# Convolution input laid out with features in rows by the host, and a new order of the first loads on two queues

## The chip, the cores and the metric

The kernel runs on one core of one Trainium2 chip. The metric is the device time of one execution in microseconds (us). PE is the matrix engine (TensorE), DVE VectorE, ACT ScalarE, POOL GpSimd, SP SyncE; SP and ACT can each issue loads into a queue of their own.

## What is computed

A tower for 64 clips of 125 frames with 256 features: a strided convolution with a layer norm, an attention block, and a feed-forward block with a dense path (attention and a gated unit) and a sparse path (two of eight experts per token). The change touches only the first step; of the reference, cut to this step:

```python
B, L, D = hidden_states.shape            # 64, 125, 256
pad_len = -L % STRIDE                    # one row of zeros behind the 125
xb = hidden_states.reshape(B, L // STRIDE, STRIDE, D)
x = jnp.einsum('btki,oik->bto', xb, conv_w) + conv_b
x = x + xb.mean(axis=2)                  # then a layer norm with gamma, beta
...
h = h + attention(layernorm(h))          # 16 heads
h = h + dense_path(layernorm(h)) + sparse_path(layernorm(h))
```

With the zero row a clip has 63 output tokens, each from a pair of frames, that is from 512 numbers.

## The kernel before

**Tiling.** Eight clips form a group (G = 8 groups). A clip has a slot of 64 rows of which 63 are tokens, two slots fill the 128 partitions, and a group has T = 4 such tiles. A tile of the input holds, per token, the 512 numbers of its pair of frames (`x_in`, 128 x 4 x 512). The convolution is a product over 512 features in XC = 4 chunks of 128: the input with features in partitions is the stationary side, `convw` the moving one, and the mean of the two frames is folded into `convw` by four DVE instructions (an identity times 0.5 is added to it).

**Phases.** In the first phase every engine has its own instruction stream, written out by hand and tied to the others by counting semaphores. `pipeline` runs `half(0, None)`, then a loop of seven passes `half(g + 1, g)`, then `half(None, 7)`. A pass works on two groups at once: the first attention of group `ga` and the second attention and feed-forward of group `gb`. In the second phase a loop over 72 tiles runs the experts, then the results are joined and stored.

**The input's path on PE.** `turn_x` transposes `x_in` with 16 matmuls against the identity into four PSUM banks, at the beginning of `half`; ACT and DVE copy two banks each into `xT`, which shares its place with `hidT` of the feed-forward; `conv` multiplies tile by tile and is called for one tile at a time between the steps of the second attention of the other group. `conv_rows` on DVE adds the bias from `rowv` and, after the fourth tile, starts the layer norm. At a loop boundary the last PE work of a pass is `route` (the router's product), the next is `turn_x`, then `score(1, gb, 0)`: two matmuls that write the mask, and sixteen records with the masked keys `kM` that POOL has made, then `values`.

**The loads.** SP issues all of them in one queue: the identity and small tables first (semaphore `s_w[0]`, 96), then the input of group 0, then `convw`, the attention weights, the router, the feed-forward weights. `load_x` makes four DMAs per group: for each of the two slots one of 62 token rows, and one for the odd last frame. The rows that no load writes are cleared by POOL at the start, and SP waits for this. In the loop SP loads group g + 2 when the transposes of group g + 1 have been done, and saves `y`. PE and ACT start by waiting for `s_w[0]` and for nine steps of `s_setup`, among them DVE's clearing of the value tiles `v`.

Of the kernel before, what the change touches and what calls it, by code (L numbers as in the profile page):

```python
# [12 lines left out]
P = 128  # L13
# [35 lines left out]
def program(nc, x, rows, cols, ident_in, mask_in, lower_in, before_in, marks_in, own_in, conv_w, attn_w, w1_in, w3_in, w2_in,  # L49
            router_in, ew13_in, ew2_in, out):  # L50
    ctx = ExitStack()
    with ctx:
# [36 lines left out]
        x_in = s1("x_in", [P, T, 2 * D])  # L89
# [38 lines left out]
        xT = hidT = s1("xT", [P, XC, GT])  # L128
# [67 lines left out]
        names = ("x pad const setup fold xt_ps xt_a xt_v conv order_a order_b var vare rstd n hbo nT_ps nT_a "  # L196
# [6 lines left out]
        (s_x, s_pad, s_const, s_setup, s_fold, s_xt_ps, s_xt_a, s_xt_v, s_conv, s_order_a, s_order_b, s_var, s_vare,  # L203
# [80 lines left out]
        def _(sp):  # L284
            def load_x(g):
                for s in range(2):
                    src = x[g, :, s]
                    sp.dma_start(x_in[SLOT * s:SLOT * s + TOK - 1, :, :],
                                 src[:, 0:L - 1, :].rearrange("j (t k) i -> t j (k i)", k=2)).then_inc(s_x, 16)
                    sp.dma_start(x_in[SLOT * s + TOK - 1:SLOT * s + TOK, :, 0:D],  # L290
                                 src[:, L - 1:L, :].rearrange("j t i -> t j i")).then_inc(s_x, 16)
# [5 lines left out]
            sp.dma_start(ident[:], ident_in).then_inc(s_w[0], 16)  # L297
            sp.dma_start(mask[:], mask_in).then_inc(s_w[0], 16)
            sp.dma_start(lower[:], lower_in).then_inc(s_w[0], 16)
            sp.dma_start(colv[:], cols).then_inc(s_w[0], 16)  # L300
            sp.dma_start(rowv[:], rows).then_inc(s_w[0], 16)
            sp.dma_start(own[:], own_in).then_inc(s_w[0], 16)
            sp.sem_inc(s_yst, PRIME)
            sp.wait_ge(s_pad, 2)
            load_x(0)
            sp.dma_start(convw[:], conv_w).then_inc(s_w[1], 16)
            sp.dma_start(attnw[:], attn_w).then_inc(s_w[2], 16)
            sp.dma_start(router[:], router_in).then_inc(s_w[2], 16)
# [399 lines left out]
        def _(pe):  # L708
# [849 lines left out]
```

## Time and profile before

| | us |
|---|---|
| runs before: lowest, median, highest | 1400.17, 1404.16, 1404.39 |
| the profiled execution | 1401.67 |
| its span, first to last instruction | 1399.7 |
| PE busy in the span | 1178.8 |
| DVE, ACT, POOL busy | 734.7, 449.9, 388.7 |
| mean granted PE clock, as a share of full speed | 0.934 |

The profile is of one execution. A page shows it as a whole; windows show each engine's busy time in a stretch; the timeline shows merged instructions in order of time, with the idle time ahead of each and what ended it. Matmuls are recorded in parts, so that sixteen matmuls on 256 columns stand as x32.

### The profile page before, as it was taken

How to read it: one execution, taken by the hardware profiler on the slowest of the kernel's cores; microseconds unless marked ns; L12 is line 12 of the kernel's file. 1: busy time of each engine (PE TensorE's matmuls, PEld its weight loads, DVE VectorE, ACT ScalarE, POOL GpSimd, SP SyncE). 2: the span in 40 equal slices, each digit the busy share in tenths (PEclk: the TensorE clock that was granted, in tenths of full speed). 3: DMA queues.
4: the chain of work that ended last, by engine and by line, in shares of the span. 5: the costliest groups of instructions: out<-in, count | busy, mean ns of one | idle time of the engine just before them, and what ended most of it. 6: DMA issues, size and time to landing. Idle time of an engine off the chain costs nothing.

```text
span 1399.7 us, 23599 instructions
## 1 busy us (share of the span) xinstructions
PE 1178.8 (84%) x7680; PEld 901.7 (64%) x7681; DVE 734.7 (52%) x1782; ACT 449.9 (32%) x947; POOL 388.7 (28%) x428
## 2 busy tenths in 40 slices
PE   0587799989997998999899979989995989999940
PEld 0465667767775776676677757766774867777730
DVE  2342564375347435644753474356445256666647
ACT  0142332333232323323332323233232334444432
POOL 0041140214023220403140232214031633344333
PEclk9787999999999999999999999999996999999985
DMA  5300000100010000000000100000030323333337
GB/s 132 130 2 4 27 28 5 30 18 31 1 46 0 32 16 30 20 12 28 19 31 1 46 0 32 16 1 16 16 126 26 125 73 104 110 109 107 116 136 238
DMA packets 38482, 71.50 MB, mean 51 GB/s; under 512 B 5757, under 2 KB 28160, under 8 KB 36480
## 3 DMA queue, kind: packets, MB, share of 16 engines
q1 hardware_dynamic: 27552, 48.68, 11.1%
q0 software_dynamic: 6672, 17.45, 3.3%
q10 hardware_dynamic: 4176, 4.13, 0.9%
q8 instruction: 70, 1.15, 0.3%
q14 instruction: 12, 0.10, 0.0%
HBM read 43.81 MB, written 27.48 MB: 51 GB/s over the span
## 4 chain that ended last, share of the span: by engine, by line
PE 67%; DVE 13%; issue 7%; ACT 6%; POOL 3%; DMA 2%; SPq 1%; DVEq 0%; ACTq 0%; POOLq 0%
PE ps L715 19%; PE ps L880 6%; PE ps L818 5%; PE ps L801 4%; PE ps L871 4%; PE ps L833 4%; PE ps L873 4%; PE ps L872 4%; PE ps L1041 4%; PE ps L721 3%; DMA x_in<-in_x 2%; PE ps L792 2%; PE ps L1018 2%; PE ps L1020 2%; PE ps L1019 2%
## 5 line engine op out<-in xcount | busy, mean ns | idle before, releaser
L1165 DVE SCALAR_TENSOR_TENSOR gate<-gate,ps 128x512 f32<-128x512 f32 x64 | 44.0, 688 | 180.9 <-ACT gate L574 180.9
L402 POOL TENSOR_TENSOR vare<-mv,epsv 128x4 f32<-128x4 f32 x24 | 4.8, 201 | 475.7 <-DVE mv L1117 475.7
L715 PE MATMUL ps<-nT,attnw 128*128 128x512 f32 x256 | 124.7, 639 | 6.4 <-ACT nT L540 6.4
L535 ACT ACTIVATE pT<-ps 128x512 f32<-128x512 f32 x128 | 76.5, 597 | 166.5 <-PE ps L818 166.5
L880 PE MATMUL ps<-w,xT 128*128 128x256 f32 x512 | 124.0, 385 | 0.4 <-DVE xT L1169 0.4
L421 POOL TENSOR_TENSOR kM<-kT,colv 128x512 f32<-128x512 f32 x64 | 66.0, 1042 | 201.4 <-PE ps L801 92.3
L1136 DVE TENSOR_REDUCE mx<-ps 128x16 f32<-128x1024 f32 x64 | 78.2, 1222 | 72.8 <-PE ps L801 72.8
L871 PE MATMUL ps<-hdT,w 128*128 128x512 f32 x256 | 109.3, 427 | 7.0 <-DVE hdT_low L1368 4.1
L818 PE MATMUL ps<-ident,probs 128*128 128x128 f32 x512 | 83.3, 286 | 30.3 <-ACT pT L535 12.4
L528 ACT ACTIVATE probs<-scores 128x1024 f32<-128x1024 f32 x64 | 67.7, 1057 | 126.3 <-DVE scores L1138 126.3
L880 PEld LDWEIGHTS ps<-w,xT 128*128 128x128 f32 x512 | 94.2, 190 | 14.4 <-DVE xT L1169 0.8
L872 PE MATMUL ps<-hdT_low,w 128*128 128x512 f32 x256 | 101.7, 397 | 0.0
L873 PE MATMUL ps<-hdT,w_low 128*128 128x512 f32 x256 | 101.6, 397 | 0.0
L833 PEld LDWEIGHTS ps<-v,pT 128*64 128x64 f32 x2048 | 70.8, 139 | 36.6 <-issue 19.9
L833 PE MATMUL ps<-v,pT 128*64 128x34 f32 x2048 | 84.1, 228 | 12.0 <-DVE o L1148 8.7
L715 PEld LDWEIGHTS ps<-nT,attnw 128*128 128x128 f32 x256 | 51.1, 205 | 65.8 <-issue 56.1
L818 PEld LDWEIGHTS ps<-ident,probs 128*128 128x128 f32 x512 | 56.5, 142 | 53.1 <-ACT probs L528 17.8
L574 ACT ACTIVATE gate<-ps 128x512 f32<-128x512 f32 x64 | 38.1, 595 | 156.6 <-PE ps L873 156.6
L1041 PE MATMUL ps<-wd,mhidT 128*128 x288 | 79.4, 398 | 10.1 <-ACT mhidT L664 6.3
L502 POOL DMA_INDIRECT back<-z,target x72 | 71.6, 995 | 38.8 <-ACT z L658 19.6
L1138 DVE TENSOR_TENSOR scores<-ps,mx 128x1024 f32<-128x1024 f32 x64 | 78.4, 1224 | 2.8
L801 PEld LDWEIGHTS ps<-kM,qE 64*128 64x128 f32 x1024 | 63.6, 191 | 24.1 <-issue 23.7
(162 smaller groups left out, 2354.8 us busy)
## 6 DMA issues: line engine op xcount, KB each, us to landing
m<-sent SPq DMA_DIRECT2D x72, 130.0 KB, 2.1
zg<-back SPq DMA_DIRECT2D x8, 1024.0 KB, 6.3
x_in<-in_x SPq DMA_DIRECT2D x16, 496.0 KB
wu_whole<-in_ew SPq DMA_DIRECT2D x1, 4096.0 KB, 13.5
my<-y_mid SPq DMA_DIRECT2D x32, 128.0 KB, 2.4
out<-my ACTq DMA_DIRECT2D x16, 252.0 KB
y_mid<-y SPq DMA_DIRECT2D x7, 512.0 KB, 3.0
attnw<-in_attn_w SPq DMA_DIRECT2D x1, 2048.0 KB, 12.9
```

The source lines that it names most:

```text
L535: act.activation(pT[:, c, :], ps[:, 2, :], ACT.Copy).then_inc(s_pT_a, 1)
L715: mm = pe.matmul(dst, left(c), right(c), start=(c == 0), stop=(c == chunks - 1))
L801: mm = pe.matmul(to, qE[a][rows, c, 2 * j + s, :, :], kM[rows, j % 2, c, s, :, :], start=False, stop=True, skip_group_check=True)
L818: mm = pe.transpose(ps[:, 2, P * x:P * x + P], probs[:, C * RR * u + x, :, :], ident[:])
L833: mm = pe.matmul(ps[SLOT * e:SLOT * e + SLOT, 3, at:at + 2 * VW], pT[:, u, P * x + SLOT * e:P * x + SLOT * e + SLOT], v[a][:, j, head(c, r ...
L871: pe.matmul(to, high, hdT[:, k, :], start=(k == 0), stop=False)
L872: pe.matmul(to, high, hdT_low[:, k, :], start=False, stop=False)
L873: mm = pe.matmul(to, low, hdT[:, k, :], start=False, stop=(k == C - 1))
L880: mm = pe.matmul(ps[:, 6 + j // 2, D * (j % 2):D * (j % 2) + D], hidT[:, i % 4, P * j:P * j + P], w2[:, i, :], start=(i == 0 and j % 2 == ...
L1041: mm = pe.matmul(ps[:, 6 + r, 0:D], mhidT[:, r, c, :], wd[:, bass.ds(e, 1), c, :].rearrange("p e i -> p (e i)"), start=(c == 0), stop=(c = ...
L1136: link("ab"[a], g, dve.tensor_reduce(mx[:, j % 2, :], by_head, AX, ALU.max))
L1138: dve.tensor_tensor(scores[:].rearrange("p x s k -> p (x s) k"), by_head, mx[:, j % 2, :].unsqueeze(2).broadcast_to([P, H, SLOT]), ALU.sub ...
```

## The change

The host now makes the layout: `turned` fills the slots with zeros behind each clip and puts the features of a tile in rows, so that tile j of group g is 128 rows (features of a chunk) of 4 x 128 numbers (chunks by tokens). The kernel loads these tiles straight into `xT`, one DMA and one semaphore `s_x[j]` per tile, and multiplies with them. `turn_x`, the copies to `xT` and POOL's clearing of `x_in` are gone; `xT` has the place that `x_in` had, `hidT` its own. What `turn_x` waited for (`s_k`, `s_lgs`, `s_rt`) is now waited for in `conv`, at tiles 0 and 2.

The early loads stand in a new order: SP issues the input first, then `mask`, `cols`, `rowv` and the rest; ACT issues identity, `convw`, attention weights and router. Each engine waits later and for less: PE for the identity (and for seven steps of `s_setup` before its first score), ACT for `s_setup` before the first queries, DVE folds `convw` first and waits for `rowv` before the first `conv_rows`. POOL clears the value tiles.

```diff
-        x_in = s1("x_in", [P, T, 2 * D])
+        xT = s1("xT", [P, T, XC, P])
...
-        xT = hidT = s1("xT", [P, XC, GT])
+        hidT = s1("hidT", [P, XC, GT])
...
             def load_x(g):
-                for s in range(2):
-                    src = x[g, :, s]
-                    sp.dma_start(x_in[SLOT * s:SLOT * s + TOK - 1, :, :],
-                                 src[:, 0:L - 1, :].rearrange("j (t k) i -> t j (k i)", k=2)).then_inc(s_x, 16)
-                    sp.dma_start(x_in[SLOT * s + TOK - 1:SLOT * s + TOK, :, 0:D],
-                                 src[:, L - 1:L, :].rearrange("j t i -> t j i")).then_inc(s_x, 16)
+                for j in range(T):
+                    sp.dma_start(xT[:, j, :, :], x[g, :, j, :, :]).then_inc(s_x[j], 16)
...
-            sp.wait_ge(s_xt_ps, XC)
+            sp.wait_ge(s_conv, T)
             load_x(1)
             with sp.Fori(0, G - 2) as g:
-                sp.wait_ge(s_xt_ps, g * XC + 2 * XC)
+                sp.wait_ge(s_conv, g * T + 2 * T)
                 load_x(g + 2)
...
         @block.gpsimd
-            pool.memset(x_in[:, 0:2, :], 0.0).then_inc(s_pad, 1)
-            pool.memset(x_in[:, 2:4, :], 0.0).then_inc(s_pad, 1)
...
+            for a in range(2):
+                pool.memset(v[a][:], 0.0).then_inc(s_setup, 1)
             pool.wait_ge(s_const, 2)
-            pool.wait_ge(s_w[0], 96)
+            pool.wait_ge(s_w[0], 32)
+            pool.wait_ge(s_row, 48)
...
         @block.scalar
             def half(ga, gb):
-                if A:
-                    for c in range(0, XC, 2):
-                        act.wait_ge(s_xt_ps, ga * XC + c + 1)
-                        act.activation(xT[:, c, :], ps[:, 4 + c, :], ACT.Copy).then_inc(s_xt_a, 1)
...
         @block.tensor
-            def turn_x(g):
-                pe.wait_ge(s_x, g * 64 + 64)
-                if not isinstance(g, int):
-                    pe.wait_ge(s_k, g * 4)
-                    pe.wait_ge(s_lgs, g)
-                if not isinstance(g, int):
-
-                    pe.wait_ge(s_rt, PRIME + (g - 1) * 2)
-                turn(x_in, 4, s_xt_ps, XC)
-
-            def conv(g, tiles_of):
-                if isinstance(g, int):
-                    pe.wait_ge(s_fold, 1)
-                pe.wait_ge(s_xt_a, g * 2 + 2)
-                pe.wait_ge(s_xt_v, g * 2 + 2)
-                for j in tiles_of:
-                    project(ps[:, 4 + j, 0:D], lambda c: xT[:, c, P * j:P * j + P], lambda c: convw[:, c, :], XC)\
-                        .then_inc(s_conv, 1)
+            def conv(g, j):
+                if isinstance(g, int):
+                    pe.wait_ge(s_fold, 1)
+                elif j == 0:
+                    pe.wait_ge(s_k, g * 4)
+                    pe.wait_ge(s_lgs, g)
+                elif j == 2:
+
+                    pe.wait_ge(s_rt, PRIME + (g - 1) * 2)
+                pe.wait_ge(s_x[j], g * 16 + 16)
+                project(ps[:, 4 + j, 0:D], lambda c: xT[:, j, c, :], lambda c: convw[:, c, :], XC).then_inc(s_conv, 1)
...
             def half(ga, gb):
-                if A:
-                    turn_x(ga)
                 if Bh:
                     score(1, gb, 0)
                     values(1, gb)
...
         @block.vector
             def half(ga, gb):
-                if A:
-                    for c in range(1, XC, 2):
-                        dve.wait_ge(s_xt_ps, ga * XC + c + 1)
-                        dve.tensor_copy(xT[:, c, :], ps[:, 4 + c, :]).then_inc(s_xt_v, 1)
                 if Bh:
                     before(1, gb, 0)
+                if not Bh:
+                    dve.wait_ge(s_row, 48)
...
+    def turned(x):
+
+        slots = np.zeros((G, T, 2, SLOT, 2 * C, P), np.float32)
+        slots.reshape(G, T, 2, 2 * SLOT, D)[:, :, :, 0:L] = np.asarray(x).reshape(G, T, 2, L, D)
+        return slots.reshape(G, T, P, XC, P).transpose(0, 4, 1, 3, 2)
```

SP's instructions at the program's start, before (the names in brackets are the semaphores that an instruction waits for):

```order
L297 DMA ident<-in_ident 128x128
L298 DMA mask<-in_mask 128x64
L299 DMA lower<-in_lower 128x64
L300 DMA colv<-in_cols 128x8
L301 DMA rowv<-in_rows 128x2048
L302 DMA own<-in_own 128x5
L288 DMA x_in<-in_x 62x4x512 [waits s_pad]
L290 DMA x_in<-in_x 1x4x256
L288 DMA x_in<-in_x 62x4x512
L290 DMA x_in<-in_x 1x4x256
L306 DMA convw<-in_conv_w 128x1024
L307 DMA attnw<-in_attn_w 128x4096
```

The same place on SP after the change:

```order
L289 DMA xT<-in_x 128x512 x4
L297 DMA mask<-in_mask 128x64
L298 DMA colv<-in_cols 128x8
L299 DMA rowv<-in_rows 128x2048
L300 DMA lower<-in_lower 128x64
L301 DMA own<-in_own 128x5
L303 DMA w_whole<-in_w 128x2048 x2
```

The input has come to the front and is four loads of one kind; identity, convolution and attention weights have left this queue. On ACT the program's start is now:

```order
L517 DMA ident<-in_ident 128x128
L518 DMA convw<-in_conv_w 128x1024
L519 DMA attnw<-in_attn_w 128x4096
L520 DMA router<-in_router 128x16
L536 ACT_TABLE_LOAD
L536 ACTIVATE nT<-ps 128x512 [waits s_nT_ps] x2
```

ACT had no loads here before; its first instruction that computes was a copy to `xT`. PE at a pass's beginning, from the loop's branch to the first convolution tile (ISA and REGISTER_ALU rows work out semaphore values), before:

```order
L231 UNCONDITIONAL_BRANCH
L231 ISA
L727 REGISTER_ALU [waits s_x]
L731 ISA [waits s_lgs,s_k]
L721 MATMUL ps<-ident,x_in 128x128 [waits s_rt]
L721 MATMUL ps<-ident,x_in 128x128 x15
L781 ISA
L792 MATMUL ps<-maskr,identr 128x512 [waits s_q]
L792 MATMUL ps<-maskr,identr 128x512
L793 ISA
L801 MATMUL ps<-kM,qE 128x2x64 [waits s_km]
```

And after the change:

```order
L233 UNCONDITIONAL_BRANCH
L233 ISA
L778 MATMUL ps<-maskr,identr 128x512 [waits s_q]
L778 MATMUL ps<-maskr,identr 128x512
L779 ISA
L787 MATMUL ps<-kM,qE 128x2x64 [waits s_km]
L787 MATMUL ps<-kM,qE 128x2x64 x7
L708 MATMUL ps<-attnw,nT 128x256 x8
L721 ISA
L726 ISA [waits s_lgs,s_k]
L708 MATMUL ps<-convw,xT 128x256 [waits s_x0]
```

The scores stand first in the pass, and the wait for the router's softmax (`s_lgs`) has moved behind the values, to the first convolution tile.

## Rows read from the trace of the kernel before

**Rows 1.** The page: busy us, share of the span and instructions of each engine.
```profile
PE 1178.8 (84%) x7680; PEld 901.7 (64%) x7681; DVE 734.7 (52%) x1782; ACT 449.9 (32%) x947; POOL 388.7 (28%) x428
```

**Rows 2.** Windows: the stage's us, busy us by engine, granted clock, DMA, GB/s.
```profile
0.00:42.20 42.20, 3.65 (x16) 3.29 (x17) 11.21 (x20) 2.37 (x3) 2.14 (x9) 1.00 0.60 179
...
262.20:390.70 128.50, 119.19 (x834) 91.57 (x834) 67.64 (x140) 40.60 (x73) 31.64 (x31) 0.96 0.07 21
```

**Rows 3.** Timeline of the start: begin, us, engine, line, instruction, idle before and its releaser.
```profile
10.36 11.47 SPq L290 DMA_DIRECT2D x_in<-in_x  x1
...
21.87 0.45 SPq L306 DMA_DIRECT2D convw<-in_conv_w  x1
...
37.72 3.65 PE L721 MATMUL ps<-ident,x_in 128*128 128x128 f32 x16 [37.72 <-DMA x_in<-in_x]
38.56 0.90 DVE L1097 SCALAR_TENSOR_TENSOR convw<-ident,convw 128x128 f32<-128x128 f32 x4 [26.44 <-DMA convw<-in_conv_w]
...
42.24 9.55 PE L715 MATMUL ps<-convw,xT 128*128 128x256 f32 x32 [0.87 <-DVE xT L1330]
46.03 0.42 DVE L1190 TENSOR_TENSOR h<-ps,rowv 128x256 f32<-128x256 f32 x1 [3.94 <-PE ps L715]
...
50.11 0.42 DVE L1190 TENSOR_TENSOR h<-ps,rowv 128x256 f32<-128x256 f32 x1 [1.30 <-PE ps L715]
51.83 0.42 DVE L1190 TENSOR_TENSOR h<-ps,rowv 128x256 f32<-128x256 f32 x1 [1.30 <-PE ps L715]
```

**Rows 4.** Windows of 2 us in the start; the last two columns are DMA and GB/s.
```profile
14.00:16.00 2.00, 0.00 (x0) 0.00 (x0) 0.00 (x0) 0.00 (x0) 0.00 (x0) 1.00 0.13 42
...
30.00:32.00 2.00, 0.00 (x0) 0.00 (x0) 0.00 (x0) 0.00 (x0) 0.00 (x0) 1.00 0.97 215
...
38.00:40.00 2.00, 2.00 (x11) 2.00 (x10) 1.20 (x5) 1.08 (x1) 0.00 (x0) 1.00 1.02 426
```

**Rows 5.** Timeline at the second loop boundary, where the second of seven passes begins.
```profile
259.91 2.04 POOL L421 TENSOR_TENSOR kM<-kT,colv 128x512 f32<-128x512 f32 x2 [0.67 <-DVE kT L1160]
...
262.22 3.58 PE L721 MATMUL ps<-ident,x_in 128*128 128x128 f32 x16 [1.53 <-issue]
262.47 2.35 POOL L440 TENSOR_TENSOR y<-h,n 128x1024 f32<-128x1024 f32 x1 [0.52 <-DMA y_mid<-y]
...
265.54 0.72 PE L792 MATMUL ps<-maskr,identr 128*128 128x512 f32 x2
265.83 0.69 DVE L1330 COPY xT<-ps 128x512 f32<-128x512 f32 x1 [0.92 <-PE ps L721]
...
267.40 1.22 DVE L1136 TENSOR_REDUCE mx<-ps 128x16 f32<-128x1024 f32 x1 [0.88 <-PE ps L801]
...
270.97 2.50 ACT L559 ACTIVATE v<-ps 64x512 f32<-64x512 f32 x4
...
273.61 0.63 PE L818 MATMUL ps<-ident,probs 128*128 128x128 f32 x4 [0.88 <-ACT v L559]
```

**Rows 6.** DMA issues of the first 60 us: KB each, us to landing.
```profile
rowv<-in_rows SPq DMA_DIRECT2D x1, 1024.0 KB, 4.9
```

**Rows 7.** Timeline of the start: the first matmul that needs attention weights.
```profile
66.87 9.17 PE L715 MATMUL ps<-nT,attnw 128*128 128x512 f32 x16 [0.69 <-ACT nT L540]
```

**Rows 8.** Timeline at the first and the last of the seven boundaries.
```profile
132.79 1.97 PE L721 MATMUL ps<-ident,x_in 128*128 128x128 f32 x16 [0.70 <-DVE lg L1230]
...
134.51 0.70 PE L792 MATMUL ps<-maskr,identr 128*128 128x512 f32 x2
...
907.38 3.56 PE L721 MATMUL ps<-ident,x_in 128*128 128x128 f32 x16 [1.40 <-DVE lg L1230]
...
910.70 0.71 PE L792 MATMUL ps<-maskr,identr 128*128 128x512 f32 x2
```

**Rows 9.** Windows behind two boundaries; the third column from the right is the granted clock.
```profile
264.00:265.00 1.00, 1.00 (x6) 1.00 (x5) 0.69 (x1) 0.00 (x0) 0.82 (x1) 0.50 0.00 0
650.00:652.00 2.00, 2.00 (x18) 1.81 (x17) 0.88 (x2) 1.20 (x2) 1.81 (x1) 1.00 0.04 8
```

More of the change, by code:

```diff
@@ L195, in program @@
         s_w = [sem(f"s_w{i}") for i in range(4)]
-        names = ("x pad const setup fold xt_ps xt_a xt_v conv order_a order_b var vare rstd n hbo nT_ps nT_a "
+        s_ident, s_row = sem("s_ident"), sem("s_row")
+        s_x = [sem(f"s_x{j}") for j in range(T)]
+        names = ("const setup fold conv order_a order_b var vare rstd n hbo nT_ps nT_a "
                  "q_ps k_ps q k km v_ps v0 v1 s_ps s_sub p pT_ps pT_a pv o oT_ps oT_a wo ss msq rms rt "
@@ L295, in save_b @@
                 sp.dma_start(y_mid[g].rearrange("j p i -> p j i"), y[:]).then_inc(s_yst, 16)
-            sp.dma_start(ident[:], ident_in).then_inc(s_w[0], 16)
+            load_x(0)
+            sp.sem_inc(s_yst, PRIME)
             sp.dma_start(mask[:], mask_in).then_inc(s_w[0], 16)
-            sp.dma_start(lower[:], lower_in).then_inc(s_w[0], 16)
             sp.dma_start(colv[:], cols).then_inc(s_w[0], 16)
[L301 to L308, printed above, removed]
+            sp.dma_start(rowv[:], rows).then_inc(s_row, 16)
+            sp.dma_start(lower[:], lower_in).then_inc(s_row, 16)
+            sp.dma_start(own[:], own_in).then_inc(s_row, 16)
             for i, w in enumerate((w1_in, w3_in)):
@@ L522, in _ @@
         def _(act):
-            act.wait_ge(s_w[0], 96)
-            act.wait_ge(s_setup, 9)
+            act.dma_start(ident[:], ident_in).then_inc(s_ident, 16)
+            act.dma_start(convw[:], conv_w).then_inc(s_w[1], 16)
+            act.dma_start(attnw[:], attn_w).then_inc(s_w[2], 16)
+            act.dma_start(router[:], router_in).then_inc(s_w[2], 16)
             def exps(a, g, j):
@@ L948, in half @@
                     turn(hd, 4, s_hdT_ps)
+                if not Bh:
+                    pe.wait_ge(s_setup, 7)
                 if A:
@@ L1099, in _ @@
             fold.then_inc(s_fold, 1)
+            dve.memset(chosen[:], 0.0).then_inc(s_setup, 1)
+            dve.wait_ge(s_setup, 3)
+            for a in range(2):
+                for s in range(2):
+                    ins = dve.memset(v[a][SLOT * s:SLOT * s + SLOT, :, :, s, HD:VW], 1.0)
+            ins.then_inc(s_setup, 1)
+            dve.tensor_copy(identr[:], ident[:]).then_inc(s_setup, 1)
+            dve.wait_ge(s_w[0], 32)
+            dve.tensor_scalar(qscale[:], colv[:, MEVEN:MEVEN + 2], QSCALE, None, ALU.mult).then_inc(s_const, 1)
+            dve.tensor_copy(maskr[:], mask[:].unsqueeze(1).broadcast_to([P, C * R, SLOT])).then_inc(s_setup, 1)
+            dve.wait_ge(s_const, 3)
+            for c in range(C):
+                ins = dve.tensor_scalar(qbias[:, c, :], qscale[:], colv[:, BQ + c:BQ + c + 1], None, ALU.mult)
+            ins.then_inc(s_setup, 1)
             dve.sem_inc(s_rt, PRIME)
@@ L1326, in half @@
                 A, Bh = ga is not None, gb is not None
[L1327 to L1330 removed]
                 if Bh:
                     before(1, gb, 0)
+                if not Bh:
+                    dve.wait_ge(s_row, 48)
                 if A:
```

31 lines of the change are left out of this document (7 added, 24 removed).

## Prediction

> **What bounds the kernel now.** I read the page's busy shares first, then the kernel cut into its stages, then the timeline of the two stages that the change touches. TensorE (PE) is busy for 84% of the span, its weight loads beside that for 64%, DVE for 52% [rows 1], but that share is a mean over unlike stages. In the first 42.2 us PE works 3.65 us; in one pass of the main loop it works 119.19 of 128.50 us [rows 2]. So the start is a wait, and the loop is a chain that runs through PE with small gaps. The change touches both: the start once, the loop at its seven passes. The second phase (from about 1110 us) is not touched.
>
> The start is a chain of loads. SyncE needs 11.47 us only to issue the second odd-row load of x, and gets to the convolution's weights at 21.87. PE's first instruction is at 37.72, ended by x. Sixteen transposes, four copies out of PSUM and the folding of the weights lie ahead of the first convolution matmul at 42.24; DVE has the fourth tile's sum at 51.83 + 0.42 = 52.25 [rows 3]. What moves x so slowly stands in the DMA columns: while x alone is under way the DMA engines are 0.13 busy at 42 GB/s, and with weights in flight 215 to 426 GB/s are moved [rows 4].
>
> At a loop boundary PE stands for 1.53 us, transposes x from 262.22 to 265.54, and only then starts the scores, whose end lets DVE take the maximum at 267.40. POOL has the first masked keys at 260.95 (two of them in 2.04 us from 259.91), so the scores wait for the transposes and for nothing else [rows 5].
>
> **The start, step by step.** x is now four loads of 128 rows by 2 KB, first in SyncE's queue; identity, convolution weights and attention weights go out from ScalarE meanwhile. The first convolution tile needs the first x load and the folded weights. Ahead of or beside these are identity, weights and two x tiles, some 1.1 MB. The nearest row is the load of `rowv`, 1 MB, which landed 4.9 us after its issue [rows 6]. The weights are ScalarE's second issue, so at about 1.2 us: 1.2 + 4.9 = 6.1, and four folds take 0.90 [rows 3]: the convolution starts near 7. If x went on at the 42 GB/s of [rows 4], its 1.05 MB would take 25 us, and the fourth tile would start at 28. I take the fast end, because the other loads of 128 rows moved at 215 GB/s and more.
>
> A convolution tile took 3.8 us at first and 1.72 us in the end (42.24 to 46.03 for the first; 51.83 less 50.11 for the last), as PE's instructions ran at half speed and then at full [rows 3]. Four tiles are 15.2 us if all are slow, and took 9.6 us after transposes that had already been slow. I take 12, so the convolution ends near 19 and DVE has the last sum at 19.4. That needs `rowv`, which now stands behind x and beside attention weights: 2.1 MB on one queue and 2.6 MB on the other, 4.8 MB. At 426 GB/s this lands near 14, at 215 GB/s near 25, and four sums of 0.42 after it end at 26.5. So the last sum comes between 18 and 26.5, and I take 21: 52.25 - 21 = 31 us gained, bounds 26 and 34.
>
> The Trainium skill, page "DMA: Bandwidth & Descriptors", section "Issuing engines are not separate DMA queues", speaks against half of this: loads from several engines interleave on the same sixteen DMA engines, and a second issuer saves only issue time. No row of this trace has two loading queues at once, so the trace doesn't decide it. By that rule the second queue is worth a few issues, and `rowv` lands late; the sum would then be made with the start's lower bound, 26 in place of 31.
>
> What the start's gain could lose behind that: the chain from DVE's last sum to the first projection is 66.87 - 52.25 = 14.6 us long [rows 3, 7] and isn't changed. It asks for the attention weights at 21 + 14.6 = 36, and they are among the 4.8 MB counted above. The feed-forward weights (3.3 MB behind `rowv`) are asked for behind the queries, about half-way through those 9.17 us of matmuls [rows 7], so after 40; 8.1 MB at 215 GB/s are there at 40. That is covered, at the worst rate just so. The clearing of the value tiles goes from DVE to POOL, which has nothing else to do, and is hidden. ScalarE's table load stood at its first copy of x; it now stands ahead of a wait and costs nothing.
>
> **The loop, step by step.** Each pass loses 16 transposes on PE, two copies on ScalarE, two on DVE. The copies lie beside PE's work: the scores started at 265.54 with a copy still to come [rows 5]. The transposes lie on the path. From the first transpose to the score's first matmul the seven boundaries took 1.72, 3.32, 2.27, 3.30, 1.71, 2.49 and 3.32 us [rows 5, 8], together 18.1. The long ones are those where PE's granted clock fell: 0.50 at 264 to 265, against 1.00 at 650 to 652 [rows 9]; that is 1.2 against 2.4 GHz, and it fell after PE had stood for 1.5 us. PE still stands there, so the slow stretch may stay and fall on the scores instead. Then only the full-speed price goes, 7 x 1.72 = 12.0. If the slow stretch goes with the transposes, 18.1 go, and up to 0.7 each more, since the boundary's first wait is no longer for the router's softmax (some 5 us): 23 at most. If something else is late at the boundary, less than 12: the second wait of the scores is for masked keys at 260.95, 1.3 us before 262.22, so nothing I can name takes more than a few tenths back. I take 16, bounds 7 and 23.
>
> Behind the scores everything moves forward together: the maximum, ScalarE's exponentials and its copies of the values (2.50 us from 270.97), then the transposes of the probabilities that wait for these copies by 0.88 us [rows 5]. The convolution's first tile now waits for the router (two register steps more ahead of it); it lies in front of that 0.88 us and is covered by it. POOL's next masked keys need the scores' end and POOL's sum, which ends at 262.47 + 2.35 = 264.82 [rows 5]; they are wanted only for the third scores of the pass, so they are covered. The new load of x is released after the fourth convolution tile and wanted a whole pass later. In the tile loop the waits for x are new, one per tile, with over 100 us of slack. Outside start and loop nothing is added.
>
> **Sum.** The profiled execution took 1401.67 us (span 1399.7), 2.5 below the median of 1404.16. 1401.7 - 31 - 16 = 1354.7, say 1355.
>
> **The rivals.**
> First: *the start's loads get in each other's way.* Both queues load at the low rate, `rowv` is last, or x stays slow. For it: attention weights have rows eight times as long as x's, and 215 GB/s was all that was moved in one stretch [rows 4]. Against: 426 in another. Gain 20 to 26 at the start: 1401.7 - 23 - 16 = 1363.
> Second: *the slow stretch at the boundaries goes.* PE has full work sooner after its pause. For it: two of the seven boundaries have no slow stretch [rows 8, 9]. Against: the pause stays. 1401.7 - 31 - 23 = 1348.
> Third: *the loop gives nothing.* The scores turn out to be held by their keys, or a wait later in the pass takes the gain back. For it: PE waits for ScalarE 0.88 us at 273.61 [rows 5]. Against: that wait lies behind the scores and moves with them. 1401.7 - 31 - 2 = 1369.
> Fourth, on the other side: *PE's clock stays at 1.2 GHz through the first half of each pass*, as transposes no longer bridge the pause. Half speed for the 30 us up to the next projection costs 15 us per pass, 105 in all: 1355 + 105 = 1460. It decides against the change from about 7 us per pass, that is 14 us of half speed. Against it: the slow stretch at 262 ended within 4 us under the same pause.
> That the loads don't come earlier at all I give no weight of its own: the order of issue is in the program.
>
> **How the numbers follow.** Forecast (1350 to 1360) 0.50, first rival 0.16, second 0.18, third 0.10, fourth 0.03, something unseen 0.03. The range takes in the first two rivals with their bounds and half of the third: from 1401.7 - 34 - 23 = 1344.7 to 1401.7 - 26 - 7 = 1368.7, opened by some 1.5 us on either side as the runs before spread over 4.2: 1343 to 1370. A difference under 0.3%, about 4 us, can't be told from none; every case but the fourth and part of the unseen is faster by more. Faster 0.95, same 0.01, slower 0.04.
>
> **What would show it.** In the profile after: first convolution matmul near 7 us and DVE's fourth sum near 21 (the start's step; a sum at 26 or later is the first rival); the scores' first matmul right at the boundary's end, within 1.6 us of the router's last (the loop's step), the pass 2 to 3 us shorter than before; the granted clock just behind the boundary tells the second rival from the forecast. A pass as long as before would make the loop's step wrong, PE standing at the first convolution matmul for x or for weights after 12 us the start's.

## The result and the profile after

| | before | after |
|---|---|---|
| median of the runs beside each other | 1402.16 us (4 runs) | 1334.65 us (1332.85 to 1335.73, 4 runs) |
| ratio, 95% interval | | 0.9545 [0.9508, 0.9582] |
| span of the profiled execution | 1399.7 | 1333.0 |
| start to the router's end of the first half | 132.09 | 99.89 |
| from there, seven loop passes | 902.15 | 865.23 |
| the rest | 365.46 | 367.88 |

The change is 4.5% faster. Of the 66.7 us of span, 32.2 come from the start and 36.9 from the seven passes; 2.4 are lost behind the loop. The forecast was 1355 in a range of 1343 to 1370, so the time lies below the range. The start was forecast with 31, the loop with 16.

The page: busy us by engine, and the queue `q8`, which I read as the one that carries PE's own instructions (packets, MB, share of time); after, and then the same queue before:

```profile
PE 1158.4 (87%) x7552; PEld 883.5 (66%) x7553; DVE 716.5 (54%) x1762; ACT 440.1 (33%) x931; POOL 389.7 (29%) x428
...
q8 instruction: 16, 0.26, 0.1%
```

```profile
q8 instruction: 70, 1.15, 0.3%
```

PE has 128 transposes fewer than in [rows 1], 16 for each of eight halves. The line of `q8` is one that the prediction never looked at: 70 packets before, 16 after. Before, nine of them fall into each pass from the second on (262 to 388 us, for one); after, none lies between 200 and 960 us. It comes back below.

The timeline of the start, after:

```profile
0.71 1.81 SPq L289 DMA_DIRECT2D xT<-in_x  x4
...
1.16 0.45 ACTq L518 DMA_DIRECT2D convw<-in_conv_w  x1
...
4.05 0.53 SPq L299 DMA_DIRECT2D rowv<-in_rows  x1
...
7.92 0.90 DVE L1066 SCALAR_TENSOR_TENSOR convw<-ident,convw 128x128 f32<-128x128 f32 x4 [7.92 <-DMA convw<-in_conv_w]
...
8.92 10.15 PE L708 MATMUL ps<-convw,xT 128*128 128x256 f32 x32 [8.92 <-DVE convw L1066]
...
17.38 1.09 DVE L1173 TENSOR_TENSOR h<-ps,rowv 128x256 f32<-128x256 f32 x3 [1.80 <-DMA own<-in_own]
...
19.11 0.42 DVE L1173 TENSOR_TENSOR h<-ps,rowv 128x256 f32<-128x256 f32 x1 [0.64 <-PE ps L708]
...
34.14 9.48 PE L708 MATMUL ps<-nT,attnw 128*128 128x512 f32 x16 [0.69 <-ACT nT L536]
```

Four loads of x are issued in 1.81 us where [rows 3] had one of 11.47. The convolution starts at 8.92 (before 42.24), the last sum ends at 19.53 (before 52.25), the queries start at 34.14 (before 66.87, [rows 7]). DVE's first sums waited not for `rowv` but for `own`, the last of three loads that share a semaphore with it: issued at 5.11, landed in 12.3 us. DMA windows, to be held against [rows 4]:

```profile
2.00:4.00 2.00, 0.00 (x0) 0.00 (x0) 0.00 (x0) 1.28 (x1) 2.00 (x2) 1.00 0.85 167
...
6.00:8.00 2.00, 0.00 (x0) 0.00 (x0) 0.08 (x1) 0.00 (x0) 0.00 (x0) 1.00 1.08 442
```

The second loop boundary, which [rows 5] show before, and the first and last ([rows 8]); timeline, after:

```profile
98.04 1.85 PE L708 MATMUL ps<-router,nT 128*128 128x8 f32 x16
99.74 0.71 PE L778 MATMUL ps<-maskr,identr 128*128 128x512 f32 x2
...
221.53 1.85 PE L708 MATMUL ps<-router,nT 128*128 128x8 f32 x16
...
222.60 2.04 POOL L415 TENSOR_TENSOR kM<-kT,colv 128x512 f32<-128x512 f32 x2 [0.68 <-DVE kT L1143]
...
223.23 0.71 PE L778 MATMUL ps<-maskr,identr 128*128 128x512 f32 x2
...
223.87 1.16 PE L787 MATMUL ps<-kM,qE 64*128 64x128 f32 x16
...
839.87 1.85 PE L708 MATMUL ps<-router,nT 128*128 128x8 f32 x16
841.57 0.71 PE L778 MATMUL ps<-maskr,identr 128*128 128x512 f32 x2
```

The scores' first matmul starts 0.15 us before the router's last ends. There is no pause any more, at none of the seven boundaries. A pass in windows, and the granted clock (third column from the right) behind the boundary:

```profile
223.20:346.65 123.45, 115.77 (x821) 88.21 (x820) 66.31 (x138) 39.39 (x71) 31.62 (x32) 0.97 0.06 22
```

```profile
224.00:225.00 1.00, 1.00 (x17) 0.88 (x17) 0.00 (x0) 0.09 (x1) 0.64 (x1) 1.00 0.61 204
225.00:226.00 1.00, 1.00 (x7) 0.90 (x6) 0.92 (x1) 0.00 (x0) 0.88 (x1) 1.00 0.00 0
...
256.00:260.00 4.00, 3.31 (x9) 2.58 (x9) 3.63 (x11) 0.60 (x1) 0.18 (x1) 0.50 0.00 0
```

The pass is 5.05 us shorter than in [rows 2]. The clock stays at 1.00 (2.4 GHz) where [rows 9] had 0.50 (1.2 GHz). In this pass one fall is left, at 254 to 261: PE stood for 0.81 us ahead of the attention's last transposes at 254.13 and for 0.69 us behind them.

So the question is where the 36.9 came from, when the forecast had 12.0 for the transposes at full speed. The two timelines place it. From the router's end to the scores' first matmul the seven boundaries took 27.7 us before and -1.0 after, which is 28.8. From there to the next router's end the passes took 874.4 and 866.3, which is 8.1. Four of the seven passes before took 123.5 to 123.6 us in this second part, like six of the seven after (123.5 to 123.6; the other 124.8). In the other three (126.2, 127.2 and 126.8 us) a fall of the clock lay on the projection behind the layer norm. In windows, this projection in the first and the second pass before:

```profile
176.52:181.88 5.36, 5.36 (x8) 2.34 (x9) 3.76 (x11) 1.45 (x2) 0.00 (x0) 0.65 0.01 3
306.75:310.29 3.54, 3.54 (x9) 1.63 (x10) 3.40 (x12) 1.45 (x2) 0.34 (x1) 1.00 0.00 0
```

It took 5.36 us at a mean granted clock of 0.65, and 3.54 at 1.00. After, it takes 3.5 in all seven passes.

### The profile page after: what moved, and what is told of

Its sections match the earlier page's. It is cut to its first block, busy times and chain, and to the rows that moved or that the text cites. A ratio compares the mean times of both kernels' runs of the same rounds, so it can differ in the third digit from the quotient of the medians.

```text
span 1333.0 us, 23281 instructions
## 1 busy us (share of the span) xinstructions
PE 1158.4 (87%) x7552; PEld 883.5 (66%) x7553; DVE 716.5 (54%) x1762; ACT 440.1 (33%) x931; POOL 389.7 (29%) x428
## 4 chain that ended last, share of the span: by engine, by line
PE 69%; DVE 13%; issue 7%; ACT 7%; POOL 3%; DMA 0%; DVEq 0%; ACTq 0%; POOLq 0%
PE ps L708 20%; PE ps L866 7%; PE ps L804 5%; PE ps L857 5%; PE ps L787 5%; PE ps L819 4%; PE ps L858 4%; PE ps L859 4%; PE ps L1027 4%; PE ps L778 2%; PE ps L1004 2%; PE ps L1006 2%; PE ps L1005 2%; DVE scores L1121 2%; DVE mx L1119 2%
## 5 line engine op out<-in xcount | busy, mean ns | idle before, releaser
L708 PE MATMUL ps<-nT,attnw 128*128 128x512 f32 x256 | 119.9, 618 | 7.0 <-ACT nT L536 7.0
L866 PE MATMUL ps<-w,hidT 128*128 128x256 f32 x512 | 124.0, 385 | 0.4 <-DVE hidT L1152 0.4
L866 PEld LDWEIGHTS ps<-w,hidT 128*128 128x128 f32 x512 | 94.2, 190 | 14.4 <-DVE hidT L1152 0.8
L1027 PE MATMUL ps<-wd,mhidT 128*128 x288 | 79.3, 398 | 10.1 <-ACT mhidT L658 6.3
L708 PE MATMUL ps<-attnw,oT 128*128 128x256 f32 x256 | 79.2, 478 | 5.5 <-ACT oT L562 5.5
```

The source lines that it names most:

```text
L708: mm = pe.matmul(dst, left(c), right(c), start=(c == 0), stop=(c == chunks - 1))
L866: mm = pe.matmul(ps[:, 6 + j // 2, D * (j % 2):D * (j % 2) + D], hidT[:, i % 4, P * j:P * j + P], w2[:, i, :], start=(i == 0 and j % 2 == ...
L1027: mm = pe.matmul(ps[:, 6 + r, 0:D], mhidT[:, r, c, :], wd[:, bass.ds(e, 1), c, :].rearrange("p e i -> p (e i)"), start=(c == 0), stop=(c = ...
```

## Experiments

From here "the seven passes" is the time from the router's end of the first half to that of the last, and "the pause" the time from the router's end to PE's next matmul at the six back edges (where the loop jumps to its start; the loop's entry is the seventh boundary). The total times are medians of runs beside runs of before; passes, pauses and packets are those of the one profiled execution. A fulfilled wait is a wait for a semaphore that was reached long ago.

**The wait for the router's softmax alone, put back in front.**

```diff
             def half(ga, gb):
                 A, Bh = ga is not None, gb is not None
+                if A and Bh:
+                    pe.wait_ge(s_lgs, ga)
                 if Bh:
                     score(1, gb, 0)
```


> The changed kernel with one wait more: PE waits for the router's softmax (s_lgs) at the front of each of the seven passes, ahead of the scores, as the transposes of x did before the change. Nothing is transposed. Theory W (the pause of about 1.4 us at the boundary is this wait, PE can't run ahead into the next pass): the pause is back at six or seven boundaries, 1.0 to 1.6 us each, with or without a fall of the clock behind it; passes of 125 to 127 us in place of 123.5, 1345 to 1356 us in all. Rival F (the pause was the loop's back edge, instructions of the longer body being fetched, and went with the 16 transposes): the wait costs the time to the softmax alone, 0.4 to 0.7 us per pass, 1337 to 1340 us.

1345.91 us, ratio 0.9628 [0.9563, 0.9692], 16 packets, passes 875.3. The masks' matmuls come 0.58 us behind the router at all seven boundaries, 0.73 later than without the wait: 5.1 us in all, but the passes are 10.1 longer. The pause is rival F's, the total theory W's: neither had both.

**The transposes kept, behind the first scores.** Before, with `turn_x(ga)` between `score(1, gb, 0)` and `values(1, gb)` and DVE's copies likewise.

> The kernel before, with the 16 transposes of x moved behind the first scores of the pass (DVE's two copies behind its first maximum); the same instructions, another order. Theory W: the pause goes, since nothing at the front waits for the router any more; the transposes still cost 1.7 to 2.3 us per pass; passes 2.5 to 4 us shorter than before, 1374 to 1385 us. Rival F: the body is as long as before, the pause of 1.0 to 1.5 us stays ahead of the scores, passes within 0.5 us of before, 1398 to 1402 us.

1385.68 us, ratio 0.9922 [0.9892, 0.9951], passes 886.4, 70 packets. Nothing waits ahead of the scores now, and at the loop's entry there is no pause; yet it stands at the six back edges, 1.02 to 1.54 us:

```profile
255.80 0.73 PE L792 MATMUL ps<-maskr,identr 128*128 128x512 f32 x2 [1.54 <-issue]
256.46 1.71 PE L801 MATMUL ps<-kM,qE 64*128 64x128 f32 x16
258.10 3.02 PE L721 MATMUL ps<-ident,x_in 128*128 128x128 f32 x16
```

The pause is rival F's; the passes, 15.8 us shorter than before or 2.3 each, come near theory W's 2.5, and the total lies just above its range. "issue" means that the profile shows nothing that PE waited for. The 54 packets above 16 are nine for each of six back edges, and the trace has them there: at each back edge one begins in the router's last 1.6 us and one within 1.1 us of PE's next matmul, the rest later in the pass. A packet has 16.4 KB (1.15 MB by 70). The loop's instructions are fetched again each time. I take a packet as 256 instructions, an estimate that the shifts below by 128 and 256 bear out.

**The start by halves: row shape and order.** Before, with x padded by the host to 128 token rows per tile (four loads of 128 rows, order as it was); and before, with the new order on two queues and x in rows of 62 as it was.

> The kernel before, with x padded by the host to 128 token rows per tile and loaded by four DMAs of 128 rows in place of two of 62 and two of one row; tokens still in rows, all transposes, copies, waits and the order of the loads as before. Theory K (a load of 62 rows moves at 42 GB/s as it occupies 0.13 of the DMA engines, and the start waits for that): x lands near 11 us, the convolution starts near 16, 1375 to 1380 us. Rival O (the start's gain is the order and the second queue): x is still fifth in the queue, the gain is under 8 us, 1394 to 1402 us. The loop isn't touched, so both expect its passes as before.

> The kernel before with the loads of the changed kernel's order on its two queues, x still as loads of 62 rows and one row, transposed on PE. Theory K: x at 42 GB/s needs 24 us from about 3, and the tables behind it wait with it; the convolution starts at 32 to 37, 1392 to 1398 us. Rival O: most of the start's 33 us are got without the new rows, the convolution starts before 20, 1375 us or less.

Padded: 1374.09 us, ratio 0.9837 [0.9768, 0.9907]; the convolution starts at 16.73, 25.5 earlier than before. Order only: 1406.39 us, ratio 1.0049 [1.0013, 1.0085]; it starts at 46.84, 4.6 later. The row shape makes most of the start's gain: 25.5 of the 33.3 us by which the convolution starts earlier after the change. Shape here means both the loads of 62 rows and those of a single row, which left together. The order alone was slower than theory K had it (32 to 37, at most 1398): this kernel keeps the old waits for all six tables, and `own`, now issued behind x at 26.18, landed at 41.3; DVE's set-up steps and then PE, at 42.31, waited for it. So it tests the order with the old waits; the later and lesser waits of the change have no run of their own. The loop has its pauses in both.

**A longer body.** The kernel after, with 40 fulfilled waits in PE's loop.

```diff
                 if A:
                     conv(ga, 0)
+                if A and Bh:
+                    for _ in range(40):
+                        pe.wait_ge(s_fold, 1)
```


> The changed kernel with 40 waits that were fulfilled long ago added to PE's instructions in the loop's body, behind the first convolution tile, where PE's array stands for 0.9 us anyway. The body is then as long as before the change (the transposes of x were 16 matmuls with their weight loads, 32 instructions, and some steps for semaphores), with no transpose and no wait that lasts. Theory F (the body's length costs a pause at the back edge, with more instruction loads by the DMA rings: 70 packets before, 16 after): the packets go back to about 70, PE pauses 1.0 to 1.5 us at the six back edges ahead of the scores and not at the loop's entry, 1342 to 1350 us. Theory W (waits make the pause): no pause, 16 packets, 1333 to 1337 us.

1334.35 us, ratio 0.9526 [0.9475, 0.9577], no pause, 16 packets. The body was not made as long as before: the 40 waits are 20 instructions a pass (1,719 of PE's in the trace, 1,699 after, 1,735 before). So this run says only that 20 more don't bring the fetches back; the length is settled further down.

**One queue for all first loads.** The kernel after, with identity and convolution weights first on SyncE, then x, the vectors, attention and router weights; nothing on ScalarE.

> The changed kernel with all first loads in SyncE's queue: identity, convolution weights, the four tiles of x, the tables, attention weights, router, the rest as it was. Theory Q (a second queue saves only the time of issue, and order within the queue does the rest): DVE's fourth sum within 2 us of the changed kernel's 19.5, 1331 to 1337 us. Rival P (two queues load faster than one): the convolution starts 2 us later or more, the fourth sum after 22, 1338 to 1345 us.

1332.42 us (1331.08 to 1332.78), ratio 0.9509 [0.9458, 0.956]; span 1328.6. The weights are folded at 4.71 (after: 7.92), the convolution starts at 6.67, the last sum ends at 15.89 instead of 19.53. The loop is as after (865.1). The second queue is not needed; the lowest time of all kernels here, though the interval overlaps with that of the change. Two things changed at once, the queue and the order, in which `rowv` and `own` now come ahead of the attention weights; the run doesn't separate them.

**Matmuls on zeros in the start,** 8 ahead of the convolution and 24 behind it, on the kernel after and on the one-queue kernel.

> The changed kernel with matmuls on zeros added to PE in the start: 8 from the beginning while the loads are awaited, 24 behind the convolution while DVE and POOL do the layer norm. Theory C (PE's clock is low in the start since PE stood before): the convolution's four tiles take about 7 us in place of 10.2, and the transposes and projections behind the layer norm run at full speed, 2 to 4 us more; 1327 to 1332 us. Rival D (what the start costs is loads and DVE's chain): rowv holds DVE's sums, under 2 us are gained, 1333 to 1337 us.

> The matmuls on zeros of e7_warm together with the single queue of e6_one_queue, where rowv comes ahead of the attention weights. Theory C with Q: convolution from about 7 us, four tiles in 7 us, rowv no longer last, DVE's fourth sum near 15 in place of 19.5, and full speed behind it: 1322 to 1330 us. Rival D: as e7_warm or slower, 1332 us or more.

1342.45 us, ratio 0.9577 [0.9525, 0.9628], and 1340.63, ratio 0.9563 [0.9511, 0.9615]. Theory C missed in both. The start gains little (queries at 33.37 and 29.40, against 34.14 and 30.50 without the zeros), and the pauses are back at the six back edges, 1.0 to 1.6 us, with 70 packets; the passes take 881.2 and 879.0. The loop's code is untouched; only 128 instructions more lie ahead of it. So where the loop lies may matter.

**The loop shifted.** Fulfilled waits in PE's queue ahead of the loop, where it stands for 12 us anyway:

```diff
                 if Bh:
                     turn_o(1, gb)
+                else:
+                    for _ in range(33):
+                        pe.wait_ge(s_fold, 1)
```
33 and 256 of them on the kernel after, 223 on before, 127 on the one-queue kernel with matmuls on zeros.

> The kernel after, with 33 waits that are already fulfilled put on TensorE's queue ahead of its loop, where TensorE stands for 12 us anyway. That is about as many instructions as the 16 transposes and their wait took there before, so the loop lies where it lay before; the loop itself is untouched. Placement theory (whether each back edge of the loop fetches its instructions again hangs on where the loop lies in TensorE's stream): the instruction queue moves about 70 packets instead of 16, a pause of 1.0 to 1.6 us stands ahead of the scores at the six back edges and none at the loop's entry, 1341 to 1346 us. Rival (the pauses of the kernels with the matmuls on zeros come from those matmuls, those of the kernel before from its wait or its slow transposes): 16 packets, no pause, 1333 to 1337.

> The kernel after, with 256 fulfilled waits at the place where the first kernel of this call has 33. Placement theory with a period of 256: 16 packets, no pauses, 1333 to 1337 us. If the number of instructions ahead of the loop matters as such (more are worse): 70 packets and six pauses, 1341 to 1346.

> The kernel before, with 223 fulfilled waits at the same place, so that its loop lies 256 instructions further than in the kernel after (an instruction packet of 16.4 KB is 256 instructions of 64 bytes). Placement theory with that period: about 16 packets; the pauses of 1.4 to 1.65 us ahead of the transposes fall to the wait for the router's softmax alone, 0.5 to 0.75 us, 1390 to 1397 us. Rival (the pauses belong to the wait and the transposes): 70 packets, pauses as before, 1398 to 1403.

> The kernel with the matmuls on zeros and all first loads on one queue (1340.6 us, 70 packets, six pauses), with 127 fulfilled waits behind those matmuls, which with the 128 instructions of the matmuls and the one wait makes a shift of 256. Placement theory with that period: 16 packets, no pauses, 1330 to 1333 us, the lowest time of all. Rival (the matmuls on zeros cause the pauses): 70 packets, 1339 to 1343.

33: 1333.14 us, ratio 0.9538 [0.9492, 0.9585], no pause. 256: 1346.66, ratio 0.9613 [0.9559, 0.9668], six pauses of 1.03 to 1.51, 70 packets, passes 888.0. Before with 223: 1396.66, ratio 0.9979 [0.995, 1.0008], 70 packets, pauses of 1.30 to 1.87. 127 with the zeros: 1366.48, ratio 0.977 [0.9721, 0.9818], 70 packets and a second pause in each pass. All four missed what the placement theory said of packets and pauses (the third's time fell into its range by luck), though its cause (waits that do nothing, ahead of an untouched loop, bring the pauses) showed. The counting was wrong: two such waits make one instruction (the pages count 23281 instructions after and 23409 with 256 waits, 128 more). So the shifts were half of those meant.

**The shift by true packets.** By my count of PE's compiled instruction stream, the loop after lies at instructions 777 to 2477; the traces bear out its length (1,699 instructions a pass after, 1,735 before) and the 33 instructions by which it starts earlier than before, but not the first number itself. So 512 waits on the kernel after (256 instructions), 428 on before (214), 254 on the zeros with one queue (127); and 138 waits inside the loop after (69), so that it starts where it starts and ends where before ends.

> The kernel after with 512 fulfilled waits ahead of the loop, which are 256 instructions in TensorE's compiled stream: the loop lies at packets 4.04 to 10.68 instead of 3.04 to 9.68. Theory of the packets' borders (it matters how many packets of 256 instructions the loop touches, and how far into the last one it ends): 17 packets in all, no pause at the six back edges, 1333 to 1337 us. Theory of the mere number of instructions ahead, or of an absolute end or start: 70 packets, pauses of 1.0 to 1.6 us, 1341 to 1350 us, as with 128 instructions.

> The kernel before with 428 fulfilled waits ahead of the loop, 214 instructions: its loop lies at packets 4.00 to 10.78 instead of 3.16 to 9.95. Theory of the borders: 17 packets; the pauses ahead of the transposes of x at the six back edges fall from 1.4 to 1.65 us to the wait for the router's softmax, 0.6 to 0.75 us, as at the loop's entry; with the slow clock behind some of the pauses 1388 to 1396 us. Theory of number, start or end: 70 packets, pauses as before, 1396 to 1402 us.

> The kernel with matmuls on zeros in the start and all first loads on one queue (1340.6 us, loop at packets 3.54 to 10.18), with 254 fulfilled waits (127 instructions): loop at packets 4.03 to 10.67. Theory of the borders: 17 packets, no pauses, 1330 to 1333 us, as low as one queue without those matmuls or up to 1.5 us lower. Other theories: 70 packets, 1340 us or more (1366 with 64 instructions).

> The kernel after with 138 fulfilled waits inside the loop's body (69 instructions a pass, behind the first convolution tile): the loop begins where it begins after (packet 3.04) and ends where the loop of the kernel before ends (9.95). If the end decides (how much of the last packet, and so how far ahead fetching has gone): 70 packets, pauses of 1.0 to 1.6 us ahead of the scores, 1341 to 1350 us and up to some us more for the waits themselves. If the start decides: 16 packets, no pauses, 1334 to 1340 us.

512: 1345.08 us, ratio 0.9629 [0.9587, 0.9672], but 16 packets, no pause, passes 865.1; the total missed its range (1333 to 1337), as the 512 waits themselves hold the layer norm's transposes back from 31.49 to 42.11. Before with 428: 1406.63, ratio 1.0049 [1.0018, 1.008], 17 packets and pauses down to 0.69 to 0.75, as the theory of the borders said, but passes of 903.5 and a total above its range (1388 to 1396). With 254 and the zeros: 1335.11, ratio 0.9553 [0.951, 0.9595], 17 packets, no pause, passes 865.0 (879.0 without the shift). The longer loop: 1387.47, ratio 0.9911 [0.9887, 0.9935], 70 packets, pauses of 1.24 to 1.61, but passes of 922.1 and a total far above the 1341 to 1350 expected: its waits cost as well, as even the first pass, which no pause precedes, takes 4.1 us more than after (127.63 against 123.49). So it shows that fetches and pauses come with the later end, not what they cost. One boundary, by the timeline, first with 256 waits and then with 512:

```profile
476.20 1.22 PE L778 MATMUL ps<-maskr,identr 128*128 128x512 f32 x2 [1.04 <-issue]
477.35 2.08 PE L787 MATMUL ps<-kM,qE 64*128 64x128 f32 x16
479.36 4.83 PE L708 MATMUL ps<-attnw,nT 128*128 128x256 f32 x14
```

```profile
478.70 1.85 PE L708 MATMUL ps<-router,nT 128*128 128x8 f32 x16
480.40 0.71 PE L778 MATMUL ps<-maskr,identr 128*128 128x512 f32 x2
481.04 1.16 PE L787 MATMUL ps<-kM,qE 64*128 64x128 f32 x16
```

In packets of 256 instructions, by that count, from the loop's start to its end:

| kernel | loop | packets fetched | pauses at back edges |
|---|---|---|---|
| after | 3.04 to 9.68 | 16 | none |
| after, 40 waits in the loop | 3.04 to 9.75 | 16 | none |
| after, 33 waits ahead | 3.10 to 9.74 | 16 | none |
| after, 512 ahead | 4.04 to 10.68 | 16 | none |
| zeros, one queue, 254 ahead | 4.03 to 10.67 | 17 | none |
| before, 428 ahead | 4.00 to 10.78 | 17 | 0.69 (softmax) |
| before | 3.16 to 9.95 | 70 | 1.37 to 1.65 |
| after, 138 waits in the loop | 3.04 to 9.95 | 70 | 1.24 to 1.61 |
| after, 256 ahead; zeros | 3.54 to 10.18 | 70 | 1.00 to 1.59 |
| before, 223 ahead | 3.60 to 10.38 | 70 | 1.30 to 1.87 |
| zeros, one queue, 127 ahead | 3.79 to 10.43 | 70 | 1.06 to 1.65, and a second one |

Neither the number of instructions ahead nor the body's length (before has the same body with and without fetches) nor an absolute place sorts these; the place against the packets does. The second pause of the last kernel gives a border:

```profile
219.05 0.73 PE L785 MATMUL ps<-maskr,identr 128*128 128x512 f32 x2 [1.56 <-issue]
219.70 0.49 PE L794 MATMUL ps<-kM,qE 64*128 64x128 f32 x4
222.09 1.65 PE L794 MATMUL ps<-kM,qE 64*128 64x128 f32 x12 [1.90 <-issue]
```

It comes behind the sixth matmul, at instruction 985, 39 short of 1024. If the borders lie there (39 instructions run ahead of those counted), every loop without fetches touches seven packets and every one with them eight. That fits all eleven rows, but is a reading of the fit; how the fetching works is not shown.

**The transposes alone.** The transposes behind the scores, as in the second experiment, and 428 waits ahead of the loop.

> The kernel before with the transposes of x between the scores and the values, so that nothing at the pass's front waits, and with 428 fulfilled waits ahead of the loop, which put it at packets 4.00 to 10.78. Theory of the borders: 17 packets, no pause at any boundary, passes of 124.8 to 126 us (1.3 to 2.4 us above the 123.5 of the kernel after: the 1.72 us of transposes at full speed), seven passes in 874 to 882 us; the waits ahead of the loop cost 6 us or so in the start, as they did in the kernel before, so 1378 to 1386 us in all. Rival (the transposes themselves bring the slow clock with them): 17 packets, no pause, but passes of 127 us or more.

1376.56 us, ratio 0.9813 [0.9793, 0.9833], 17 packets, no pause, passes 871.6 (124.0 and 125.2 by turns): no fetches and no pause, as the theory of the borders said; passes and total came out some 2 us below its numbers. Sixteen transposes and their copies cost 6.4 us in seven passes where nothing waits ahead of them and they stand behind the scores.

The seven passes by what stands at the boundary. "Ahead" is the time from the router's end to the scores' first matmul, summed over the seven boundaries; "slow projections" counts the passes in which a fall of the clock lay on the projection behind the layer norm (5.2 to 5.4 us in place of 3.5):

| transposes | softmax wait | fetches | ahead | slow projections | seven passes | kernel |
|---|---|---|---|---|---|---|
| no | no | no | -1.0 | 0 | 865.2 | after |
| behind the scores | no | no | -1.0 | 0 | 871.6 | behind the scores, shifted |
| no | yes | no | 4.1 | 1 | 875.3 | wait in front |
| no | no | yes | 6.9 | 2 | 888.0 | after, 256 waits |
| behind the scores | no | yes | 7.0 | 1 | 886.4 | behind the scores |
| ahead of the scores | yes | no | 20.8 | 6 | 903.5 | before, shifted |
| ahead of the scores | yes | yes | 27.7 | 3 | 902.2 | before |

These prices don't add. Alone, the transposes cost 6.4, the wait 10.1, the fetches 13.9 to 22.8 over three kernels. The 22.8 are of an execution that was the slowest of its four (1355.93; median 1346.66, lowest 1339.86); by the medians of whole kernels, fetches cost 8 to 12 us (1342.45 and 1346.66 against 1334.65, 1340.63 against 1332.42). With transposes and wait both there, taking the fetches away gained nothing: it took 6.9 us from the boundaries, but the passes behind them grew by 8.3 (874.4 to 882.7), as the fall lay on the projection in six passes instead of three. In these two kernels the transposes also stand ahead of the scores; no run separates that place from the wait. Before, shifted, by timeline and by windows:

```profile
266.89 3.01 PE L721 MATMUL ps<-ident,x_in 128*128 128x128 f32 x16 [0.75 <-DVE lg L1233]
269.56 1.20 PE L792 MATMUL ps<-maskr,identr 128*128 128x512 f32 x2
```

```profile
267.00:268.00 1.00, 1.00 (x9) 1.00 (x10) 0.00 (x0) 0.42 (x1) 0.48 (x2) 0.81 0.40 135
268.00:269.00 1.00, 1.00 (x6) 1.00 (x6) 0.69 (x1) 0.18 (x1) 1.00 (x1) 0.50 0.00 0
```

After only 0.75 us of standing, with nothing fetched, the granted clock falls to 0.50 here and the transposes and masks run at half speed, as in [rows 5, 9]; at two other of its boundaries, behind 0.69, they took 1.7 us, the full-speed time. Without any pause the same transposes take 1.8 us (261.77 to 263.57 with the transposes alone) at 1.00.

## Why the prediction was right or wrong

**The start: right in size.** 31 forecast (bounds 26 to 34), 32.7 measured at the last sum. Convolution near 7: 8.92, as its weights took 6.7 us and not the 4.9 of [rows 6]. Four tiles 12 us: 10.15. `rowv` between 14 and 25: issued at 4.05 and landed in 11.7, so at 15.8; what held the first sums was `own`, until 17.38, a load that the prediction doesn't name. Last sum near 21: 19.53. The x rows move at the fast rate, and the padded kernel shows their shape to be the reason for 25.5 us. The second queue is not what made the gain: on one queue, with another order, the last sum comes 3.6 us earlier. That fits the Trainium skill, page "DMA: Bandwidth & Descriptors", section "Issuing engines are not separate DMA queues", by which a second issuer saves issue time only. As queue and order changed together, the run alone doesn't prove it. What the prediction drew from that page for `rowv` (a start of 26) did not come.

**The loop: the failed step.** The term was 16 with a ceiling of 23; the passes give 36.9. The step that failed is "PE still stands there, so the slow stretch may stay and fall on the scores instead", with up to 0.7 each for the pause. PE doesn't stand there any more: its pause is gone at all seven boundaries. The router's wait was indeed 0.7 us (0.69 to 0.75 in before, shifted), but the other half of the 1.37 to 1.65 us came with a fetch of instructions, and the change, which takes 33 instructions out ahead of the loop and 36 out of it, moves the loop to where none is needed. With both gone the clock doesn't fall at the boundary. Ahead of the scores the passes get back 18.1 of transposes, 9.6 of pauses (0.70, 1.53 and 1.40 of them stand in [rows 5, 8]) and 1.0 by the overlap of 0.15 at each boundary. Behind the scores they get back 8.1, as no later fall of the clock lies on the projection any more, where before it did in three passes. The forecast had nothing for these 8.1, and 4.9 at most for the pauses. Why the later fall lies where it lies is open.

That the loop now lies free of fetches is luck: nothing in the change aims at it. With 256 waits ahead of it, which cost the start nothing that shows, the same loop makes a kernel of 1346.66 us, inside the forecast range.

A row said so: [rows 8] has 0.70 at the loop's entry, where nothing is jumped over, and [rows 5] 1.53 at a back edge "<-issue". The code is the same at both, so 0.8 us needed a cause of its own. The page's instruction queue, with 70 packets, points to it.

**The rivals.** The second (the slow stretch goes, 1348) was the true direction, but for another reason than it gave (full work sooner after a pause that stays); its price had 4.9 of the 9.6 for the pauses and nothing behind the scores. The first and third didn't come. The fourth didn't either, but its mechanism is near: with the 22.8 us of the 256-wait execution, PE ran at 0.50 for 81.9 us of the seven passes, against 51.2 after. By an estimate from these two, half of the 30.7 more, some 15 us, is lost to the clock; the boundaries, 6.9 us against -1.0, account for about the rest.

**Behind the loop** nothing was forecast. It is 2.4 us longer; over all kernels here it lies between 365.5 and 368.9 without an order that I can see, and the cause stays open.

## What to carry to other kernels

Where an engine stands at a loop's back edge for "issue" and less at the loop's entry, look at its instruction queue's packets: a body of some 1,700 of PE's instructions ran free or lost 14 to 23 us in seven passes of the profiled executions (8 to 12 by the medians), by where it lay. Price a pause by its length and by what then runs at the lower clock, there and later in the pass, and price causes that end in the same pause together. A load that keeps the DMA engines 0.13 busy, as those of 62 rows and one row did here, can be worth a new layout by the host: 25.5 us.

## What was not expected of the hardware

- A loop of unchanged code fetches its instructions again at every back edge (nine packets of 16.4 KB, a pause of 1.0 to 1.9 us) or not at all; a shift by 128 instructions turned the one into the other.
- A pause of 0.75 us was followed by a granted clock of 0.50 for about 3 us in the kernel before, shifted; behind 0.59 us, in the kernel with the wait in front, the second boundary stayed at full speed.
- A fall of the clock that lasts as long costs more or less by what it lies on: on the projection, 5.4 us in place of 3.5.
- 256 fulfilled waits ahead of the loop cost the start nothing that shows, 512 held it back by 10.6 us.
